# Streaming context attention over 64 heads, with a split-precision small-head attention and a re-ordered linear attention

## The chip, the cores and the metric

The kernel runs on one core of one Trainium2 chip. The metric is the time of one execution on the device in microseconds (us). The core has a matrix engine (TensorE, PE in the profile), VectorE (DVE), ScalarE (ACT), GpSimd (POOL), SyncE (SP, which issues the DMAs here) and sixteen DMA engines. Each engine runs its own instructions in order; semaphores tie them together.

## The reference

A network of four layers, each with an attention over a long context (xattn), a mixer (attn) and an ffn. `x` is 4 batches of 256 tokens of 256 channels; the context is 4 x 4096 x 256, all in f32. Cut to the blocks that the change touches:

```python
def _L0_xattn_ref(x, context, Wq, Wk, Wv, Wo, q_norm_w, k_norm_w):   # 16 heads of 16 channels
    q, k, v = heads(x @ Wq.T), heads(context @ Wk.T), heads(context @ Wv.T)
    q, k = rope(rms_norm(q, q_norm_w)), rope(rms_norm(k, k_norm_w))
    attn = softmax(einsum('bhtd,bhsd->bhts', q, k) * scale)
    return einsum('bhts,bhsd->bhtd', attn, v) @ Wo.T
# _L1_xattn_ref: the same without norm and rope, plus a bias by relative position on the scores
def _L2_ffn_ref(...):                                       # 32 heads of 8 channels, 256 tokens a batch
    q, k, v = xn @ wq, xn @ wk, xn @ wv
    o = softmax(q k^T / sqrt(8)) v @ wo + x                 # then a mixture of 8 small MLPs
def _L3_xattn_ref(x, y, ...):                               # linear attention
    q, k = softmax(heads(x @ Wq.T + bq)), softmax(heads(y @ Wk.T + bk))    # over the 16 channels
    v = heads(y @ Wv.T + bv)
    kv = einsum('bhnd,bhne->bhde', k, v)                    # sums over 4096 tokens
    out = q + (q kv) / sum(q * sum(k))
```

## The kernel before, in words

Constants: P = 128 partitions, B = 4 batches, T = 256 tokens, C = 256 channels, S = 4096 context tokens, H = 16 heads. The blocks run one after the other. Inside a block the code is written as phases: a phase gives each engine its list of instructions and ends with a barrier of all engines.

**Context attention of layers 0 and 1** (`attend_context`, L2552) runs once per batch. Per head of 16 channels, keys and queries are f32 values split into three bf16 parts each and stacked to 96 rows, so that one bf16 product gives a score at nearly f32 precision. Row 97 holds the negated maximum of a query. A head has sixteen *guards* (L2634, 128 queries x 512 keys), whose row maxima VectorE takes (L2755); `negate` (L2762), `shift` (L2648) and `place_shift` bring the maximum into row 97. Then come eight *units* of 4 x 128 keys: `scores` (L2662, four products into two banks), the exponent on ScalarE (L2863, 128x1024), and `weigh` (L2675, values times probabilities, four products in four column tiles of TensorE). `output` (L2688) folds the four tiles. TensorE's order is written out by hand: the guards of head h+1 stand between the units of head h, two or three to a unit, the first at the very start of head h. At the end of a batch the phase ends, and `output_product` (L2895, L2901) multiplies by Wo.

The 96 key rows of a head lie in DRAM once per part and are wanted in several copies. `load_keys` (L2541) brings them with three DMAs (3, 2 and 1 copies of 128 KB) into one of three slots. SP issues the load of head h+2 once the scores of head h-1, the slot's last user, are done. The same phase also makes the next batch's keys and values (`NextKeys`, in layer 0 with rope `RopeKeys`): one of sixteen steps in each head, through PSUM bank `SPARE`, with stores to DRAM from SP.

**Layer 2 ffn** (`l2_ffn`, L1782): per batch, projection of q, k, v, then 32 copies of q under a mask (`qz`), so that a 128-row product picks out 8 channels. `attend` (L1557) runs a head as scores (L1848, f32), two maxima (L1601), two exponents (L1635), transposes (L1583), values (L1855, in 32-column tiles).

**Layer 3 attention** (`l3_xattn`, L459): one phase per batch and one behind it. A pair of 128-token tiles is projected to k and v (L576, two products over 256 channels for each); VectorE adds the bias (L591), takes maximum (L597) and sum (L602) and normalises (L609), POOL subtracts (L622), and `sums` (L561) adds up k^T v with a column of ones.

Of the kernel before, what the change touches and what calls it, by code (L numbers as in the profile page):

```python
# [10 lines left out]
BF16 = mybir.dt.bfloat16  # L11
# [4 lines left out]
P = 128  # L16
B, T, C = 4, 256, 256
N = B * T
# [440 lines left out]
def l3_xattn(core):  # L459
# [4 lines left out]
    with ExitStack() as c:  # L464
# [6 lines left out]
        ek, kk = sb([P, 4, 2, C]), sb([P, 3, 2, C])  # L471
        ksmall = sb([P, 3, 2, 2, H])
        v = sb([P, 4, 2, CT, P + 1])
        kv, ks = sb([P, CT, P]), sb([P, CT, P])
        ksum = sb([P, CT])
# [52 lines left out]
        pairs = [(ch, i) for ch in range(S // KC) for i in range(CH // 2)]  # L528
        with phase(core) as (block,):
            @block.gpsimd  # L530
            def _(pool):
                nc.gpsimd.memset(v[:, :, :, :, P:P + 1], 1.0)
        for b in range(B):
            names = ["landed_even", "landed_odd", "product_ready", "k_biased", "max_done", "centred", "exp_done",
                     "sum_done", "inverted", "k_ready", "v_ready", "kv_done"]
            with phase(core, *names) as (block, landed_even, landed_odd, product_ready, k_biased, max_done, centred,
                                         exp_done, sum_done, inverted, k_ready, v_ready, kv_done):
                landed = (landed_even, landed_odd)

                h2 = lambda ap: ap.rearrange("p t (h c) -> p (t h) c", h=H)  # L540
                flat = lambda ap: ap.rearrange("p t h -> p (t h)")
                spread2 = lambda ap: flat(ap).unsqueeze(2).to_broadcast([P, 2 * H, D])

                @block.sync
                def _(sp):
                    for ch in range(S // KC):
                        if ch >= 2:

                            sp.wait_ge(product_ready, (ch - 1) * CH // 2)
                        sp.dma_start(ctx[:, ch % 2, :, :],  # L550
                                     d["ctxT"][b, :, ch * KC:(ch + 1) * KC].rearrange("(k p) n -> p k n", p=P)
                                     ).then_inc(landed[ch % 2], 16)

                @block.tensor
                def _(pe):
                    def sums(j):
                        pe.wait_ge(k_ready, j + 1)
                        pe.wait_ge(v_ready, j + 1)
                        for i in range(2):
                            for f in range(CT):  # L560
                                mm = nc.tensor.matmul(ps[:, 4 + f, 0:P + 1], kk[:, j % 3, i, f * P:(f + 1) * P],  # L561
                                                      v[:, j % 4, i, f, :], start=j == 0 and i == 0,
                                                      stop=j == len(pairs) - 1 and i == 1)
                        mm.then_inc(kv_done, 1)

                    for j, (ch, i) in enumerate(pairs):
                        if i == 0:
                            pe.wait_ge(landed[ch % 2], 16 * (ch // 2 + 1))
                        if j >= 2:
                            pe.wait_ge(k_biased, j - 1)  # L570
                            pe.wait_ge(v_ready, j - 1)
                        for t in range(2):
                            for kind in range(2):
                                out = ps[:, 2 * (j % 2) + kind, t * C:(t + 1) * C]
                                for k in range(CT):
                                    mm = nc.tensor.matmul(out, ctx[:, ch % 2, k, (2 * i + t) * P:(2 * i + t + 1) * P],  # L576
                                                          wkv[:, k, kind * C:(kind + 1) * C], start=k == 0,
                                                          stop=k == CT - 1)
                        mm.then_inc(product_ready, 1)
                        if j >= 3:  # L580
                            sums(j - 3)
                    for j in range(len(pairs) - 3, len(pairs)):
                        sums(j)

                @block.vector
                def _(dve):
                    def biased(j):
                        dve.wait_ge(product_ready, j + 1)
                        if j >= 4:
                            dve.wait_ge(k_ready, j - 3)  # L590
                        nc.vector.tensor_tensor(ek[:, j % 4], ps[:, 2 * (j % 2), :].rearrange("p (t c) -> p t c", t=2),  # L591
                                                bkv[:, 0:C].unsqueeze(1).to_broadcast([P, 2, C]),
                                                ALU.add).then_inc(k_biased, 1)
                        dve.wait_ge(k_biased, j + 1)
                        if j >= 2:
                            dve.wait_ge(centred, j - 1)
                        nc.vector.tensor_reduce(flat(ksmall[:, 0, j % 2]), h2(ek[:, j % 4]), AX.X,  # L597
                                                ALU.max).then_inc(max_done, 1)

                    def norm(j):  # L600
                        dve.wait_ge(exp_done, j + 1)
                        nc.vector.tensor_reduce(flat(ksmall[:, 1, j % 2]), h2(ek[:, j % 4]), AX.X,  # L602
                                                ALU.add).then_inc(sum_done, 1)
                        dve.wait_ge(sum_done, j + 1)
                        nc.vector.reciprocal(flat(ksmall[:, 2, j % 2]), flat(ksmall[:, 1, j % 2])).then_inc(inverted, 1)
                        dve.wait_ge(inverted, j + 1)
                        if j >= 3:
                            dve.wait_ge(kv_done, j - 2)
                        nc.vector.tensor_tensor(h2(kk[:, j % 3]), h2(ek[:, j % 4]), spread2(ksmall[:, 2, j % 2]),  # L609
                                                ALU.mult).then_inc(k_ready, 1)  # L610

                    for j in range(len(pairs)):
                        biased(j)
                        if j >= 1:
                            norm(j - 1)
                    norm(len(pairs) - 1)

                @block.gpsimd
                def _(pool):
                    for j in range(len(pairs)):  # L620
                        pool.wait_ge(max_done, j + 1)
                        nc.gpsimd.tensor_tensor(h2(ek[:, j % 4]), h2(ek[:, j % 4]), spread2(ksmall[:, 0, j % 2]),  # L622
                                                ALU.subtract).then_inc(centred, 1)

                @block.scalar
                def _(act):
                    for j in range(len(pairs)):
                        act.wait_ge(product_ready, j + 1)
                        if j >= 4:
                            act.wait_ge(kv_done, j - 3)  # L630
                        nc.scalar.copy(v[:, j % 4, :, :, 0:P], ps[:, 2 * (j % 2) + 1, :].rearrange(
                            "p (t f c) -> p t f c", t=2, f=CT)).then_inc(v_ready, 1)
                        act.wait_ge(centred, j + 1)
                        nc.scalar.activation(ek[:, j % 4, :, :], ek[:, j % 4, :, :], ACT.Exp).then_inc(exp_done, 1)
            with phase(core, "w", "num_ready", "den_ready", "rden_ready", "done") as (
                    block, w, num_ready, den_ready, rden_ready, done):
                @block.vector
                def _(dve):
                    link = chain(dve, w)
                    for f in range(CT):  # L640

                        link(nc.vector.tensor_copy(ksum[:, f:f + 1], ps[:, 4 + f, P:P + 1]))
                        link(nc.vector.scalar_tensor_tensor(out=kv[:, f, :], in0=bkv[:, C + f * P:C + (f + 1) * P],
                                                            scalar=ksum[:, f:f + 1], in1=ps[:, 4 + f, 0:P],
                                                            op0=ALU.mult, op1=ALU.add))
                        nc.vector.tensor_tensor(kv[:, f, :], kv[:, f, :], core.block16[:, :], ALU.mult)
# [910 lines left out]
def attend(core, heads, spans, score, turns, weigh, per_bank, dest):  # L1557
# [5 lines left out]
    with ExitStack() as c:  # L1563
# [3 lines left out]
        with phase(core, "scored", "max_done", "exp_done", "inv_done", "normed", "turned", "copied", "weighed",  # L1567
# [27 lines left out]
            def _(dve):  # L1595
                def maxima(i):
                    dve.wait_ge(scored, i + 1)
                    if i >= 4:
                        dve.wait_ge(exp_done, 2 * (i - 3))
# [1725 lines left out]
```

## Time and profile before

| | |
|---|---|
| median of 3 runs | 6992.88 us (6990.83 to 6993.13) |
| the profiled execution's own time | 6995.77 us |
| its span, first to last instruction | 6993.6 us |
| mean granted TensorE clock | 0.923 |
| busy: TensorE / VectorE / ScalarE / GpSimd | 5808.4 / 4067.7 / 3125.3 / 1084.1 us |
| layer 0 context attention | 214.0 to 1438.0 us |
| layer 1 context attention | 2546.5 to 3695.0 us |
| layer 2 ffn, the four batches of attention | 5782.8 to 6169.2 us |
| layer 3 context attention, the four batches | 6328.5 to 6685.0 us |

Busy time is that of instructions on an engine. TensorE's instructions overlap: a row's duration is from its start to the end of its results, so the pace of a loop is read from the distance between starts. A granted clock of 1.00 is 2.4 GHz, 0.50 is 1.2 GHz. "Idle before" names what released an engine after a wait.

### The profile page before, as it was taken

How to read it: one execution, taken by the hardware profiler on the slowest of the kernel's cores; microseconds unless marked ns; L12 is line 12 of the kernel's file. 1: busy time of each engine (PE TensorE's matmuls, PEld its weight loads, DVE VectorE, ACT ScalarE, POOL GpSimd, SP SyncE). 2: the span in 40 equal slices, each digit the busy share in tenths (PEclk: the TensorE clock that was granted, in tenths of full speed). 3: DMA queues.
4: the chain of work that ended last, by engine and by line, in shares of the span. 5: the costliest groups of instructions: out<-in, count | busy, mean ns of one | idle time of the engine just before them, and what ended most of it. 6: DMA issues, size and time to landing. Idle time of an engine off the chain costs nothing. (4 is left out here: it accounts for less than half of the span.)

```text
span 6993.6 us, 99585 instructions
## 1 busy us (share of the span) xinstructions
PE 5808.4 (83%) x34724; PEld 3229.1 (46%) x34724; DVE 4067.7 (58%) x8607; ACT 3125.3 (45%) x7764; POOL 1084.1 (16%) x1140
## 2 busy tenths in 40 slices
PE   5799898969578749999998897788877788888877
PEld 3344443424345424444445554333333575557754
DVE  5566576839521247667682332889888665525631
ACT  3465555520123225455453111889889334532211
POOL 4333232004333421001000002111100000001100
PEclk8899999979799979999998898999998899998998
DMA  3323232130388632223211113322321000031100
GB/s 117 95 80 97 80 93 68 56 113 0 123 246 258 201 98 84 80 77 89 60 49 31 33 37 104 96 88 86 94 72 49 31 7 1 1 116 50 46 16 26
DMA packets 284005, 550.46 MB, mean 79 GB/s; under 512 B 31998, under 2 KB 189572, under 8 KB 264692
## 3 DMA queue, kind: packets, MB, share of 16 engines
q1 hardware_dynamic: 265172, 494.00, 24.0%
q0 software_dynamic: 18336, 50.09, 1.9%
q8 instruction: 280, 4.59, 0.3%
q14 instruction: 217, 1.78, 0.1%
HBM read 415.25 MB, written 128.75 MB: 78 GB/s over the span
## 5 line engine op out<-in xcount | busy, mean ns | idle before, releaser
L2755 DVE TENSOR_REDUCE t<-banks 128x1 f32<-128x512 f32 x2048 | 1347.2, 687 | 361.5 <-PE banks L2634 296.3
L2863 ACT ACTIVATE t<-banks 128x1024 f32<-128x1024 f32 x1024 | 1049.6, 1025 | 700.7 <-PE banks L2662 547.6
L3094 ACT ACTIVATE t<-banks,t 128x256 f32<-128x256 f32 x2048 | 939.9, 542 | 82.2 <-DVE t L3031 60.1
L2634 PE MATMUL banks<-t 96*128 96x512 bf16 x2048 | 792.0, 395 | 134.1 <-PEq L67 79.6
L3031 DVE TENSOR_REDUCE t<-banks 128x4 f32<-128x1024 f32 x512 | 623.0, 1218 | 98.0 <-PE banks L2977 56.1
L2675 PE MATMUL banks<-t 128*17 128x256 f32 x8192 | 642.4, 385 | 16.4 <-ACT t L2831 13.5
L2662 PE MATMUL banks<-t 97*128 97x256 bf16 x4096 | 618.9, 273 | 0.0
L3094 ACT ACTIVATION_READ_ACCUMULATOR t<-banks,t 128x1 f32 x2048 | 523.4, 274 | 0.0
L2662 PEld LDWEIGHTS banks<-t 97*128 97x128 bf16 x4096 | 387.1, 98 | 221.0 <-issue 77.4
L2634 PEld LDWEIGHTS banks<-t 96*128 96x128 bf16 x2048 | 197.3, 97 | 624.5 <-DVE t L2755 421.2
L2990 PE MATMUL banks<-t 128*17 128x256 f32 x4096 | 326.1, 404 | 163.4 <-DVE t L3042 111.4
L2329 PE MATMUL banks<-xn_feat,t 128*128 128x512 f32 x640 | 357.7, 649 | 18.3 <-DMA xn_feat<-in_ctxT 14.4
L2977 PE MATMUL banks<-t 96*128 96x256 bf16 x2048 | 327.3, 285 | 51.1 <-PEq L67 24.3
L2375 POOL CAST t<-t 128x512 bf16<-128x512 f32 x144 | 88.0, 611 | 1717.1 <-DVE t L2368 1717.1
L2342 PE MATMUL banks<-t,xn_feat 128*128 128x256 f32 x1280 | 348.4, 398 | 0.0
L2977 PEld LDWEIGHTS banks<-t 96*128 96x128 bf16 x2048 | 184.7, 102 | 265.9 <-ACT t L3094 156.5
L2342 PEld LDWEIGHTS banks<-t,xn_feat 128*128 128x128 f32 x1280 | 232.0, 192 | 109.7 <-issue 65.3
L2675 PEld LDWEIGHTS banks<-t 128*17 128x17 f32 x8192 | 136.6, 95 | 298.1 <-issue 247.9
L576 PE MATMUL banks<-t 128*128 128x256 f32 x1024 | 239.6, 391 | 31.3 <-DMA t<-in_ctxT 31.3
L1275 DVE TENSOR_TENSOR t<-banks,t 128x192 f32<-128x192 f32 x127 | 45.5, 358 | 374.7 <-ACT t L1245 374.7
L1635 ACT ACTIVATE t<-banks,t 128x256 f32<-128x256 f32 (+1 forms) x384 | 171.9, 453 | 200.1 <-DVE t L1601 200.0
L1514 PE MATMUL banks<-xn_feat,t 128*128 128x512 f32 x512 | 224.7, 600 | 10.6 <-PEq L67 10.6
(436 smaller groups left out, 9253.7 us busy)
## 6 DMA issues: line engine op xcount, KB each, us to landing
t<-in_L_ffn_w SPq DMA_DIRECT2D x127, 640.0 KB, 5.8
t<-scratch_k SPq DMA_DIRECT2D x192, 384.0 KB
t<-scratch_k SPq DMA_DIRECT2D x192, 256.0 KB
scratch_k<-t SPq DMA_DIRECT2D x128, 384.0 KB, 15.4
xn_feat<-in_ctxT SPq DMA_DIRECT2D x80, 512.0 KB, 15.7
t<-in_ctxT SPq DMA_DIRECT2D x48, 512.0 KB
scratch_k<-t SPq DMA_DIRECT2D x192, 128.0 KB, 2.4
t<-scratch_k SPq DMA_DIRECT2D x192, 128.0 KB
```

The lines of the kernel that those rows point to most:

```text
L576: mm = nc.tensor.matmul(out, ctx[:, ch % 2, k, (2 * i + t) * P:(2 * i + t + 1) * P], wkv[:, k, kind * C:(kind + 1) * C], start=k == 0, sto ...
L2329: mm = self.core.nc.tensor.matmul(self.out, self.w[:, k, f * P:(f + 1) * P], self.ctx[:, c % 2, k, :], start=k == 0, stop=k == CT - 1)
L2342: mm = nc.tensor.matmul(self.v_out[:, t * C:(t + 1) * C], self.ctx[:, c % 2, k, (2 * f + t) * P:(2 * f + t + 1) * P], self.w_v[:, k, :], s ...
L2634: mm = nc.tensor.matmul(ps[:, 4 + g % 2, :], qstack[0:SHIFT, h, t * P:(t + 1) * P], kstack[0:SHIFT, slot(h), kc * KC:(kc + 1) * KC], start ...
L2662: mm = nc.tensor.matmul(out, kstack[:, slot(h), kt * P:(kt + 1) * P], qstack[:, h, :], start=True, stop=True)
L2675: mm = nc.tensor.matmul(ps[PART * j:PART * j + VW, OUT, 0:T], v[:, 4 * e + j, h, :], p[:, i % 3, j * T:(j + 1) * T], start=e == 0, stop=e ...
L2755: nc.vector.tensor_reduce(gm[:, h % 2, g // NK, g % NK:g % NK + 1], ps[:, 4 + g % 2, :], AX.X, ALU.max).then_inc(max_done, 1)
L2863: nc.scalar.activation(p[:, i % 3, :].rearrange("p (b t) -> p b t", b=2), ps[:, 2 * (i % 2):2 * (i % 2) + 2, :], ACT.Exp).then_inc(exp_don ...
L2977: mm = nc.tensor.matmul(ps[:, 2 * (i % 3) + j // 2, (j % 2) * T:(j % 2 + 1) * T], kstack[0:SHIFT, slot(h), kt * P:(kt + 1) * P], qstack[0: ...
L2990: mm = nc.tensor.matmul(ps[PART * j:PART * j + VW, OUT, 0:T], scaled[:, i % SL, j, :], p[:, i % SL, j * T:(j + 1) * T], start=e == 0, stop ...
L3031: nc.vector.tensor_reduce(nm[:, i % 4, :], ps[:, 2 * (i % 3):2 * (i % 3) + 2, :].rearrange("p b (j t) -> p (b j) t", j=2), AX.X, ALU.max, ...
L3094: nc.scalar.activation(p[:, i % SL, j * T:(j + 1) * T], ps[:, 2 * (i % 3) + j // 2, (j % 2) * T:(j % 2 + 1) * T], ACT.Exp, bias=nm[:, i % ...
```

## The change

Layers 0 and 1: the four phases become one over 64 heads (512 units). Guards run ten units ahead instead of eight: at unit e of head h stand guards 2g and 2g+1 of head (i+10)//8 with g = (i+10)%8. At e = 6 the shift of head h+1 comes first and then guards 0 and 1 of head h+2. Values of units i-3 and i-2 are taken together on odd i, with four buffers of probabilities instead of three. The next batch's keys are made at one step in six units instead of eight, over all batches' units. The product with Wo (`turn`, `apply`) stands in the stream and shares bank `SPARE` with `output` and the new keys (`claim_spare` waits until it is free). `load_keys` and the condition for issuing it are as before.

Layer 2 ffn: q and k are projected once for all batches, split into three bf16 parts and stored in DRAM (`split_small_heads`); per batch twelve DMAs build stacks of 72 rows, for the next batch during the heads of this one; scores are bf16 products on these. The two maxima become one reduction; values use 128-column blocks.

Layer 3: one phase for all batches; only k is projected, the sums are k^T times the context itself (257 columns), and Wv is applied once per batch (`turn`, `values`, `apply`). The normalising product moves from VectorE to GpSimd, the context is also loaded token-major.

```diff
+    PERIOD, PS, LAG = 6, 4, 2
+    OUTPUT = {gap(EU * (head + 1) + 3): head for head in range(HEADS - 1)}
             def _(sp):
-                for h in range(H):
-                    if h + 2 < H:
-                        if h >= 1:
-                            sp.wait_ge(qk, EU * h)
-                        load_keys(sp, keys, kstack, h + 2, slot(h + 2), k_in[(h + 2) % 3])
+                for i in range(UNITS):
+                    head, e = i // EU, i % EU
+                    if e == 0 and head + 2 < HEADS:
+                        if head >= 1:
+                            sp.wait_ge(qk, EU * head)
+                        b, h = (head + 2) // H, (head + 2) % H
+                        if h == 0:
+                            new.all_stored(sp, b)
+                        load_keys(sp, keys[b], kstack, h, (head + 2) % 3, k_in[(head + 2) % 3])
...
+                    if chunk is not None and chunk + 2 < new.chunks:
+                        new.load_chunk(sp, chunk + 2)
+                    if new_unit(i, STORE_AT) is not None:
+                        new.store(sp, new_unit(i, STORE_AT))
...
+                for i in range(UNITS + LAG):
+                    head, e = i // EU, i % EU
+                    ahead, g = divmod(i + EU + 2, EU)
+                    if i < UNITS and e == 6 and head + 1 < HEADS:
+                        negate(head + 1)
+                        place_shift(head + 1)
+                    if i < UNITS and ahead < HEADS:
+                        maxima(ahead, 2 * g)
+                    if i < UNITS and e == 0 and bias is not None:
+                        add_near(head)
+                    if i < UNITS and ahead < HEADS:
+                        maxima(ahead, 2 * g + 1)
```

```diff
 # layer 2 ffn
-                        mm = nc.tensor.matmul(bank[:, t * T:(t + 1) * T], qz[:, h, t * P:(t + 1) * P], k[:, h // 16, :],
-                                              start=True, stop=True)
+                        mm = nc.tensor.matmul(bank[:, t * T:(t + 1) * T], qstack[b % 2][0:SPLIT, h, t * P:(t + 1) * P],
+                                              kstack[b % 2][0:SPLIT, h, :], start=True, stop=True)
+            def load_stacks(sp, b, landed):
+                for r in range(3):
+                    sp.dma_start(qstack[b % 2][3 * HD * r:3 * HD * (r + 1), :, :],
+                                 d["scratch_h"][0, :, :, :, b * T:(b + 1) * T].rearrange("p d h n -> (p d) h n")
+                                 ).then_inc(landed, 16)
+                for slot in range(9):
+                    sp.dma_start(kstack[b % 2][HD * slot:HD * (slot + 1), :, :],
+                                 d["scratch_h"][1, slot // 3, :, :, b * T:(b + 1) * T]).then_inc(landed, 16)
+def split_small_heads(core, w, x, scale, dest):
...
+                    nc.vector.scalar_tensor_tensor(out=rest[:, i % 2, :], in0=ps[:, i, :], scalar=scaled(i),
+                                                   in1=parts[:, i % 4, 0, :], op0=ALU.mult,
+                                                   op1=ALU.subtract).then_inc(rest_done, 1)
+                    nc.vector.tensor_copy(parts[:, i % 4, 1, :], rest[:, i % 2, :]).then_inc(middle_done, 1)
+                    nc.vector.tensor_tensor(parts[:, i % 4, 2, :], rest[:, i % 2, :], parts[:, i % 4, 1, :],
+                                            ALU.subtract).then_inc(low_done, 1)
 # layer 3
+                    for t in range(2):
+                        for f in range(CT):
+                            mm = nc.tensor.matmul(ps[:, low_bank(b) + f, 0:C + 1], kk[:, j % 4, t, f * P:(f + 1) * P],
+                                                  y[:, g % 4, 2 * (j % 2) + t, :], start=j % PAIRS == 0 and t == 0,
+                                                  stop=j % PAIRS == PAIRS - 1 and t == 1)
```

## Rows read from the trace of the kernel before

**Rows 1.** Windows: stretch, length, busy (instructions) by engine, TensorE clock, DMA share, GB/s.
```profile
214.00:1438.00 1224.00, 1142.59 (x8400) 525.44 (x8400) 812.53 (x1476) 686.46 (x847) 323.56 (x288) 0.96 0.29 79
2546.50:3695.00 1148.50, 1092.07 (x8624) 520.52 (x8624) 826.94 (x1597) 595.36 (x678) 84.79 (x96) 0.96 0.26 74
5782.80:6169.20 386.40, 347.76 (x1632) 220.55 (x1632) 226.80 (x812) 199.44 (x657) 1.80 (x1) 0.96 0.00 1
6328.50:6685.00 356.50, 306.08 (x1568) 270.27 (x1568) 221.40 (x376) 77.88 (x128) 67.87 (x65) 0.91 0.15 48
```

**Rows 2.** Timeline (start, duration, work, idle before): a turn of heads, layer 0.
```profile
1286.51 16.37 SPq L2541 DMA_DIRECT2D t<-scratch_k  x6
...
1300.41 0.61 PE L2662 MATMUL banks<-t 97*128 97x256 bf16 x4
1301.05 1.82 SPq L2541 DMA_DIRECT2D t<-scratch_k  x3
1303.15 0.39 PE L2634 MATMUL banks<-t 96*128 96x512 bf16 x1 [0.59 <-DMA t<-scratch_k]
1303.58 0.69 DVE L2755 TENSOR_REDUCE t<-banks 128x1 f32<-128x512 f32 x1 [0.40 <-PE banks L2634]
```

**Rows 3.** Timeline: the first key load of layer 0's last batch, into idle lanes.
```profile
1185.08 3.75 SPq L2541 DMA_DIRECT2D t<-scratch_k  x6
...
1201.10 0.61 PE L2634 MATMUL banks<-t 96*128 96x512 bf16 x1 [3.02 <-DMA t<-scratch_k]
```

**Rows 4.** Windows: nine microseconds while a key load runs.
```profile
1290.00:1299.00 9.00, 8.90 (x80) 3.47 (x74) 8.10 (x13) 5.67 (x7) 0.00 (x0) 1.00 0.19 58
```

**Rows 5.** Timeline of TensorE: one unit in layer 0's last batch.
```profile
1313.40 0.39 PE L2634 MATMUL banks<-t 96*128 96x512 bf16 x1
1313.62 0.60 PE L2662 MATMUL banks<-t 97*128 97x256 bf16 x4
1314.06 0.38 PE L2634 MATMUL banks<-t 96*128 96x512 bf16 x1
1314.37 0.63 PE L2675 MATMUL banks<-t 128*17 128x256 f32 x8
1314.93 0.28 PE L2662 MATMUL banks<-t 97*128 97x256 bf16 x1
```

**Rows 6.** Timeline: negates of layer 0, two heads apart, and the last.
```profile
613.26 0.16 DVE L2762 TENSOR_REDUCE t<-t 128x2 f32<-128x16 f32 x1
...
650.11 0.16 DVE L2762 TENSOR_REDUCE t<-t 128x2 f32<-128x16 f32 x1
...
1416.59 0.17 DVE L2762 TENSOR_REDUCE t<-t 128x2 f32<-128x16 f32 x1
```

**Rows 7.** Timeline of TensorE: one head of layer 2's ffn.
```profile
5815.36 1.13 PE L1848 MATMUL banks<-t 128*128 128x256 f32 x4
5816.33 0.60 PE L1583 MATMUL banks<-ident,t 128*128 128x128 f32 x4
5816.86 1.05 PE L1855 MATMUL banks<-t 128*32 128x256 f32 x4
5817.84 0.48 PE L1848 MATMUL banks<-t 128*128 128x256 f32 x1
```

**Rows 8.** Timeline of one pair of layer 3, and its POOL group by lines.
```profile
6394.57 3.62 PE L576 MATMUL banks<-t 128*128 128x256 f32 x16
6398.03 1.05 PE L561 MATMUL banks<-t 128*128 128x129 f32 x8
6398.92 0.38 PE L576 MATMUL banks<-t 128*128 128x256 f32 x1
...
L622 POOL TENSOR_TENSOR t<-t 128x512 f32<-128x512 f32 x64 | 67.7, 1059 | 275.1 <-DVE t L597 275.1
```

**Rows 9.** Windows: queries of 512-byte pieces being loaded.
```profile
599.00:605.00 6.00, 6.00 (x44) 2.44 (x37) 4.30 (x8) 4.08 (x6) 2.49 (x2) 1.00 0.96 168
```

**Rows 10.** Windows: a stretch of layer 2 in which TensorE often stands.
```profile
5226.00:5440.00 214.00, 166.06 (x1448) 66.27 (x1444) 179.86 (x391) 208.95 (x915) 0.00 (x0) 0.87 0.15 47
```

More of the change, by code:

```diff
@@ L530, in _ @@
             @block.gpsimd
             def _(pool):
[L532 to L632, printed above, removed]
@@ L2677, in weigh, with output @@
                                               tile_position=(0, PART * j))
                     mm.then_inc(pv, 1)
[L2680 to L2686 removed]
+                def output(head):
+                    claim_spare((out_done, head + 1))
+                    pe.wait_ge(taken, head + 1)
@@ new lines, in _ @@
+                for g in range(GU):
+                    guard(0, g)
+                shift(0)
+                for g in range(4):
+                    guard(1, g)
+                for i in range(UNITS + LAG):
+                    head, e = i // EU, i % EU
+                    ahead, g = divmod(i + EU + 2, EU)
+                    if i < UNITS and e != 6 and ahead < HEADS:
+                        guard(ahead, 2 * g)
+                    if i < UNITS:
+                        scores(i)
+                    if i < UNITS and e != 6 and ahead < HEADS:
+                        guard(ahead, 2 * g + 1)
+                    if i >= LAG and i % 2 == 1:
+                        weigh(i - LAG - 1)
+                        weigh(i - LAG)
+                    if i < UNITS and e == 6 and head + 1 < HEADS:
+                        shift(head + 1)
+                        if ahead < HEADS:
+                            guard(ahead, 0)
+                            guard(ahead, 1)
+                    new_keys(i)
+                    if i in OUTPUT:
+                        output(OUTPUT[i])
+                    if i in TURN:
+                        turn(TURN[i])
+                    if i in APPLY:
+                        apply(*APPLY[i])
@@ L2749, in _ @@
+                output(HEADS - 1)
+                turn(B - 1)
+                for t in range(QT):
+                    apply(B - 1, t)
             @block.vector
@@ new lines, in new_keys @@
+                def new_keys(i):
+                    if not rope and new_unit(i, both(2)) is not None:
+                        new.take_rest(dve, new_unit(i, both(2)))
+                    if rope:
+                        for step in range(3):
+                            if new_chunk(i, 11 + step) is not None:
+                                new.refine(dve, step, new_chunk(i, 11 + step))
+                        if new_unit(i, (17, 19)) is not None:
+                            new.take_rest(dve, new_unit(i, (17, 19)))
@@ L2822, in _ @@
-                finish(H - 1)
+                for g in range(4):
+                    maxima(1, g)
+                for i in range(UNITS + LAG):
+                    head, e = i // EU, i % EU
+                    ahead, g = divmod(i + EU + 2, EU)
+                    if i < UNITS and e == 6 and head + 1 < HEADS:
+                        negate(head + 1)
[6 more added lines that the diff above has]
+                        maxima(ahead, 2 * g + 1)
+                    new_keys(i)
+                    if i in OUTPUT:
+                        finish(OUTPUT[i])
+                    if i in APPLY:
+                        add_output(*APPLY[i])
@@ new lines, in before @@
+                def before(i):
+                    if not rope and new_unit(i, both(2)) is not None:
+                        new.high(act, new_unit(i, both(2)), nc.scalar.copy)
+                    if not rope and new_unit(i, both(5)) is not None:
+                        copy_values(new_unit(i, both(5)))
+                    if rope and new_unit(i, both(2)) is not None:
+                        new.copy_product(act, new_unit(i, both(2)))
+                    if rope and new_chunk(i, 10) is not None:
+                        new.take_logs(act, new_chunk(i, 10))
@@ L2873, in _ @@
-                take(H - 1)
-            if new:
-                @block.gpsimd
-                def _(pool):
-                    for u in range(new.units):
-                        if rope and u % CT == 0:
-                            new.rotate(pool, u // CT)
-                            new.normalise(pool, u // CT)
-                        new.low_parts(pool, u)
+                for i in range(UNITS + LAG):
+                    head, e = i // EU, i % EU
+                    if i < UNITS:
+                        before(i)
+                        act.wait_ge(qk, i + 1)
+                        if bias is not None and e == 0:
+                            act.wait_ge(biased, head + 1)
+                        if i >= PS:
+                            act.wait_ge(pv, i - PS + 1)
+                        nc.scalar.activation(p[:, i % PS, :].rearrange("p (b t) -> p b t", b=2),
+                                             ps[:, 2 * (i % 2):2 * (i % 2) + 2, :], ACT.Exp).then_inc(exp_done, 1)
+                        after(i)
+                    if e == 1 and head >= 1:
+                        take(head - 1)
+                    if i in TURN:
+                        copy_turned(TURN[i])
@@ L2885, in output_product, with _ @@
+                copy_turned(B - 1)
+            @block.gpsimd
+            def _(pool):
+                for u in range(new.units):
+                    if rope and u % CT == 0:
+                        new.rotate(pool, u // CT)
+                        new.normalise(pool, u // CT)
+                    new.low_parts(pool, u)
 def output_product(core, att, attT, wo, b):
```

795 lines of the change are left out of this document (460 added, 335 removed).

## The prediction

> **What bounds the kernel now.** I read the stage windows first [rows 1]: in the two context attentions that are rebuilt (layer 0 at 214, layer 1 at 2546.5) TensorE is busy for 1142.59 of 1224.00 and 1092.07 of 1148.50 us, in layer 2's ffn for 347.76 of 386.40, in layer 3's attention for 306.08 of 356.50. So TensorE's order of work sets the pace of all four, and what is left is the edges of their four batches. Then the timeline at one turn from head to head [rows 2], since the change moves the point at which a head's keys are first needed. It shows the chain that I hold to decide: a head's last scores start at 1300.41 and SP issues the key load of the head three further on at 1301.05, .64 later (three DMAs). The load before that one went out at 1286.51, so a head lasts 14.54; the first guard on its keys runs at 1303.15, 16.64 after the issue, after .59 us of waiting for the DMA. (The row of 1286.51 counts six DMAs, as it holds both loads.) Into lanes that were idle the same load took 16.0 (issue 1185.08, guard 1201.10, which had waited 3.02 us for it) [rows 3]. So it is not traffic that makes it long: while it runs, the DMA share is .19 and 58 GB/s are moved [rows 4]. Today the guard comes one head and some 2.1 us behind the issue, so a head of 14.5 us just hides it. Next the unit loop [rows 5] and the length of heads from their negates [rows 6]; for the other stages TensorE's loops [rows 7, 8].
>
> **Layers 0 and 1.** A unit now is guard .22, scores .44, guard .31, values .56, together 1.53 us [rows 5]. Taking values of two units together spares one change of operand kind: the guard after scores then costs .22 for .31, and a second group of eight behind a first some .43 for .56. That is an estimate, with 0 and .56 as its ends; I take .22 for each pair, .9 for a head. A head without new keys then needs 16 x .22 + 8 x .44 + 4 x 1.08 + 1.2 (shift and output, an estimate) = 12.6 us of TensorE.
>
> But the guards move from 8 units ahead to 10. The load of head h+2 still goes out when the last scores of head h-1 are done, and its first guard now stands at unit 6 of head h, ahead of that head's last scores in TensorE's order. Everything behind a waiting guard waits as well. So one head's last scores release a load, the load releases the guard, and the guard the next head's last scores: a ring. Its period is .64 (scores to issue) + 16.0 (load) + 1.4 (guard to maximum .43, the maximum .69 [rows 2], next guard .22, and .06 between them), that is 18.04 us, with 16.3 for the load under other traffic 18.34. It is longer than the 12.6 of TensorE and longer than today's 14.5. In heads with new keys TensorE has more to do: two such heads of layer 0 take 36.84 us, 18.42 each [rows 6], of which some 4.2 is new-key work (against 8 x 1.53 and 1.9 for the turn); spread over 6 units for 8 it is 5.6 a head, so 18.42 - .9 + 1.4 = 18.9, a little over the ring. In layer 1 TensorE's mean is 1092.07/64 = 17.1 a head [rows 1], so 17.1 to 17.9 after the change, under the ring: I take 18.4.
>
> Layer 0: 39 us until the load of head 3 goes out (16.0 for head 1's keys, one head of 18.9, 4 to fill the guards' lead, an estimate); 36 heads with new keys at 18.9 = 680; 24 without at 18.1 = 434; 17.4 from the last load to the last scores behind it; then head 62 at some 13 and head 63 with its tail at 18.6 (today 21.4 from the last negate at 1416.59 to the stage's end at 1438.00 [rows 6], shift and product in it). Sum 1203 against 1224.00: -21. What pays the ring is the batch edges: today 1224.00 - 48 x 18.42 - 16 x 14.54 leaves 107 us for four of them, of which three go. Layer 1: 36.5 + 36 x 18.4 + 24 x 18.1 + 49 = 1182 against 1148.50: +33. Together +12.
>
> SP is passed too: its stores and chunk loads now stand between key loads in unit order. A store that waits for POOL's low parts would hold the next key load behind it; they are placed at least one unit behind the work that they wait for, so I price this at nothing; each us of lateness there costs 36 us in a layer.
>
> **Layer 2 ffn.** TensorE's head is scores .97, transposes .53, values .98: 2.48 us [rows 7]. Scores become two bf16 products of 256 columns; four of them take .44 [rows 5], so .22, and .09 for the change of kind: .31. Transposes and values keep their columns. So 1.82, taken as 1.85; DVE (one maximum for two) and ACT stay under that at some 1.5. Four batches of 32 x 1.85 + 8 (today 96.6 - 79.4 = 17 of edge; the masked copies of queries and the projections go) = 270. What comes new, once: eight units of 512 columns with three DVE steps of about .69 each [rows 2], 16.6, with the first product and the last store 25.5; values for all tokens, 8 x .97 and its drain, 11.5; and the first load of the stacks, 2.36 MB in pieces of 512 bytes, uncovered. Such pieces moved at 168 GB/s [rows 9], so 14 us; at the 58 GB/s of a load on few lanes [rows 4] 41. I take 30, nearer the slower end as it too is cut into few rows. The later loads lie beside 67 us of a batch. Sum 337 against 386.40: -49 (from -65 to -38).
>
> **Layer 3.** A pair is sixteen projection passes 3.46 and eight passes for sums .89: 4.35 [rows 8]. After it: eight for the keys alone 1.73, and eight of 257 columns for 129, at the .216 of a pass of 256: 1.74. So 3.47; 64 pairs take 222. POOL now has two products of 1.06 a pair [rows 8], 2.1, still inside 3.47; DVE loses one of four. The edges, now 356.5 - 278 = 78 us over four phases, become 3.5 start, 9 for three turns between batches, 4 for the clock rising, 9 of stalls on loads (a chunk is twice the bytes) and 19 of drain, estimates: 45. Sum 267 against 356.50: -89, between -70 and -100.
>
> **Sum.** +12 - 49 - 89 = -126 from the profiled execution's 6995.77 (span 6993.6 and 2.2 around it; the median of the runs is 6992.88, 2.9 lower): 6870, and I say 6871.
>
> **Rivals.** *The loads stay hidden* (A): if the keys arrive before unit 6, the stream runs at TensorE's pace, 13.2 to 13.6 a plain head and 17.9 to 19 with new keys: layer 0 22 + 36 x 19 + 28 x 13.2 + 9 = 1085, layer 1 1056 by the same sum with 17.9 and 13.6. That is -232 in place of +12, with the rest 6625. For it speaks only that a guard today waits no more than .59; against it that it waits at all, at a place two units later [rows 2]. Chance .10. In between, a load some 1 us shorter when the stores are spread (B): 120 x 1 = 120, 6750; .08.
>
> *The clock falls in the ring* (C, slower). With the ring TensorE stands some 5 us in each plain head. In a stretch of layer 2 where it is busy for 166.06 of 214.00 us the granted clock is .87, that is about a quarter of the time at 1.2 GHz instead of 2.4 [rows 10]; where it is busy throughout it is 1.00 [rows 4]. If the clock in plain heads falls to .65, their 12.6 us of work become 19.4, and with the guard's 1.4 the period 20.8 for 18.1: 48 x 2.7 = 130; heads with new keys at .9 take 1 us more, 72: 7071. It costs the whole gain from 1.05 us a head over 120 heads. Against it: even today's batch edges with TensorE idle leave these stages a clock of .96 [rows 1], and while a part of the head's work lies beside the load, a slower unit costs nothing. Chance .11. The Trainium skill (TensorE: Matmul & The Clock Gate, section "HAM oscillation — how this bites in real kernels") tells of a loop in which a DMA wait ahead of every burst sets the clock back each time; by that this rival would be the result, and it is the rule that speaks most against the change.
>
> *The gains of layers 2 and 3 don't come* (D): a stack load longer than its batch, or POOL at over 1.7 us beside DVE, bring back 2.48 a head or 4.35 a pair: some 50 to 100 lost, 6920 to 6970; .09.
>
> **How the numbers follow.** The forecast has .62 and its own range is 6800 to 6930: the ring at 17.6 to 18.6 is 60 us to either side, the stack load and layer 3's edges 15 to 20. With D, and B in part, 6735 to 6985 holds 8 in 10; A and C lie outside. Within 0.2% (14 us, which a measurement can't tell from no change) is .04, slower .11 (C, with a little of D), faster .85.
>
> **What would show it.** In the changed kernel's waits: TensorE's guards waiting for the key DMA some 4 to 5 us in each plain head, issue to guard 16 us; negates 18 us apart in both layers, in the last batch too (A: 13 to 14); the granted clock of these stages above .9 (C: below .85). Stage lengths near 1203, 1182, 337 and 267; ffn heads 1.85 apart, layer 3's pairs 3.47. The prediction is wrong if the last batches' heads are shorter than 15 us, or if a ring is there but set by another wait.

## The result

The changed kernel takes 7004.82 us (median of 18 runs, 6988.3 to 7016.95) against 6992.51 (18 runs, 6986.3 to 6996.46): a ratio of 1.0017, interval 1.0010 to 1.0024. It is 12 us slower where 122 us less were forecast. Its profiled execution took 6988.3 us (span 6986.5), 16 below its median.

The stage windows of the changed kernel (columns as in [rows 1]): layer 0's and layer 1's context attention, layer 2's ffn in two parts (what is done once, then the four batches), layer 3's attention, and a stretch of layer 0's last batch.

```profile
212.90:1489.00 1276.10, 1126.91 (x8400) 551.57 (x8400) 806.13 (x1473) 687.42 (x845) 322.29 (x288) 0.93 0.28 76
2597.00:3880.00 1283.00, 1108.47 (x8624) 554.05 (x8624) 814.82 (x1593) 596.84 (x677) 84.65 (x96) 0.94 0.22 66
5964.00:6028.90 64.90, 24.02 (x64) 14.06 (x65) 17.74 (x34) 4.80 (x9) 7.35 (x1) 0.70 0.45 85
6028.90:6265.30 236.40, 222.47 (x1279) 171.82 (x1280) 178.93 (x525) 192.07 (x641) 0.00 (x0) 0.92 0.22 31
6430.20:6672.20 242.00, 237.99 (x1103) 207.44 (x1104) 173.50 (x307) 42.39 (x68) 132.86 (x128) 0.99 0.44 136
1258.80:1468.40 209.60, 171.12 (x1332) 74.77 (x1324) 125.28 (x233) 94.08 (x100) 0.00 (x0) 0.85 0.13 39
```

Against [rows 1]: TensorE has less to do in layer 0 (1126.91 for 1142.59) and yet the stage is 52 us longer; layer 1 is 134 longer. Layers 2 and 3 give back 85 and 114. That the total comes out near the kernel before is a coincidence of the two. The forecast had 1203, 1182, 337 and 267; measured are 1276, 1283, 301 and 242. These four misses (+73, +101, -36, -25) add up to +113: the forecast of 6870 then becomes 6983, against the 6988.3 of this execution.

One head of layer 0's last batch in the changed kernel, from TensorE's and SP's timelines (start, duration, work, idle before; the first row runs on into the next load and so counts four DMAs):

```profile
1344.52 19.35 SPq L2672 DMA_DIRECT2D t<-scratch_k  x4
1344.85 1.91 PE L2833 MATMUL banks<-t 128*17 128x256 f32 x16
...
1349.18 1.06 PE L2833 MATMUL banks<-t 128*17 128x256 f32 x16
...
1357.71 0.60 PE L2804 MATMUL banks<-ident,t 128*1 128x128 f32 x4
...
1360.50 0.61 PE L2790 MATMUL banks<-t 96*128 96x512 bf16 x2 [2.19 <-DMA t<-scratch_k]
...
1361.68 0.61 PE L2790 MATMUL banks<-t 96*128 96x512 bf16 x1 [0.57 <-DVE t L2926]
1362.08 1.06 PE L2818 MATMUL banks<-t 97*128 97x256 bf16 x4
...
1363.17 0.70 SPq L2672 DMA_DIRECT2D t<-scratch_k  x1
```

This is the ring: a load goes out at 1344.52; the guard on it runs at 1360.50, 15.98 later, released by the key DMA; 1.58 later come the last scores, and 1.09 after these starts the next load, 18.65 after the first. The wait stands in the view of waits for that batch too (engine, line, what it waited for: us in total, times, longest):

```profile
PE banks L2790 <- DMA t<-scratch_k: 27.1, 11, 3.6
```

The negates of the changed kernel, by line (first and last start): heads with new keys in layer 0's second batch, then heads without, in its last. That is 120.2/6 = 20.03 us and 245.9/13 = 18.92 us a head, where [rows 6] have 18.42 and [rows 2] 14.54.

```profile
L2933 DVE TENSOR_REDUCE t<-t x7: 160/163/170, 669.5 to 789.7; 128x2 f32<-128x16 f32 x7
...
L2933 DVE TENSOR_REDUCE t<-t x14: 170/170/171, 1222.5 to 1468.4; 128x2 f32<-128x16 f32 x14
```

### The profile page after: what moved, and what is told of

It reads as the page before. It is cut to its first block and busy times, and to the rows that moved or that the text cites. A ratio compares the mean times of both kernels' runs of the same rounds, so it can differ in the third digit from the quotient of the medians.

```text
span 6986.5 us, 97375 instructions
## 1 busy us (share of the span) xinstructions
PE 5643.3 (81%) x33972; PEld 3192.0 (46%) x33972; DVE 3974.2 (57%) x8285; ACT 3088.4 (44%) x7694; POOL 1151.2 (16%) x1204
## 5 line engine op out<-in xcount | busy, mean ns | idle before, releaser
L2790 PE MATMUL banks<-t 96*128 96x512 bf16 x2048 | 816.0, 407 | 339.1 <-DMA t<-scratch_k 138.3
L2818 PE MATMUL banks<-t 97*128 97x256 bf16 x4096 | 649.7, 283 | 1.2 <-ACT t L3055 1.0
L2833 PE MATMUL banks<-t 128*17 128x256 f32 x8192 | 583.5, 406 | 0.0
L2818 PEld LDWEIGHTS banks<-t 97*128 97x128 bf16 x4096 | 404.9, 101 | 270.2 <-issue 97.9
L3178 PE MATMUL banks<-t 128*17 128x256 f32 x4096 | 327.2, 405 | 155.0 <-DVE t L3230 102.7
L2833 PEld LDWEIGHTS banks<-t 128*17 128x17 f32 x8192 | 195.4, 100 | 273.5 <-issue 164.1
L1242 PE MATMUL banks<-t 96*128 96x256 f32 x508 | 143.6, 405 | 89.6 <-DVE t L1350 89.6
```

What stands on the lines that cost most here:

```text
L2790: mm = nc.tensor.matmul(ps[:, 4 + g % 2, :], q[0:SHIFT, h, t * P:(t + 1) * P], kstack[0:SHIFT, head % 3, kc * KC:(kc + 1) * KC], start=Tru ...
L2818: mm = nc.tensor.matmul(out, kstack[0:ROWS, head % 3, kt * P:(kt + 1) * P], qstacks[head // H % 2][0:ROWS, head % H, :], start=True, stop= ...
L2833: mm = nc.tensor.matmul(ps[PART * j:PART * j + VW, OUT, 0:T], values[head // H % 2][:, 4 * e + j, head % H, :], p[:, i % PS, j * T:(j + 1) ...
L3178: mm = nc.tensor.matmul(ps[PART * j:PART * j + VW, OUT, 0:T], scaled[:, i % SL, j, :], p[:, i % SL, j * T:(j + 1) * T], start=e == 0, stop ...
```

## The experiments

Two theories stood after this. *Ring*: the key load, released by a head's last scores and awaited ahead of the next head's last scores, sets the period. *Pace*: the stream's own order on TensorE (new keys closer together, values in pairs, the turn) sets it, and the late load is incidental. A third question was how much the clock adds. Layer 0's heads without new keys are called plain.

**Each half alone.** `e1` takes layer 2's ffn and layer 3's attention from the kernel before, `e2` layers 0 and 1.

```diff
 # e1, in the changed kernel          # e2, in the kernel before
-l3_xattn, attend, l2_ffn: changed    -l3_xattn, attend, l2_ffn: as before
+l3_xattn, attend, l2_ffn: as before  +l3_xattn, attend, l2_ffn, split_small_heads: changed
```

> Only layers 0 and 1 are changed; layer 2's ffn and layer 3's attention are as before. By both theories of the stream (the ring of key loads sets its period; or TensorE's own pace with the new keys closer together does) the loss lies in these two stages, 52 us in layer 0 and 134 us in layer 1 by the two profiles: 7165 to 7200. If the stages of layers 2 and 3 lost or gained by what happens before them, it is not the sum of the parts.

> Only layer 2's ffn and layer 3's attention are changed. The two profiles show 83 us less in the one and 106 less in the other: 6795 to 6815, against 6855 that the prediction's terms (-49 and -89) would give. Faster than both kernels in either case.

Measured: 7182.25 us for layers 0 and 1 alone (ratio 1.0271, 1.0254 to 1.0288), 6800.93 for layers 2 and 3 alone (0.9727, 0.971 to 0.9743). +191 and -191: the halves add up to nothing, where the two together measured +12, and the loss lies wholly in the stream.

**A faster load.** In `e3` and `e4` a key load is six DMAs of one copy each.

```diff
     for part, (first, count) in enumerate(K_RUNS):
-        src = keys[part, h * D:(h + 1) * D, :].unsqueeze(0).to_broadcast([count, D, S])
-        sp.dma_start(kstack[first * D:(first + count) * D, slot, :], src).then_inc(landed, 16)
+        for copy in range(count):
+            rows = (first + copy) * D
+            sp.dma_start(kstack[rows:rows + D, slot, :], keys[part, h * D:(h + 1) * D, :]).then_inc(landed, 16)
```

> The changed kernel, with each key load issued as six DMAs of one copy (16 rows of keys each) instead of three of 3, 2 and 1 copies. If few lanes make the load long, it now takes 5 to 8 us. Ring theory: then the guards find their keys, heads fall to TensorE's pace (13 to 14.5 us without new keys, 17.5 to 19 with them), the stages to some 1090 and 1070, and the time to 6570 to 6640. Pace theory (TensorE's order in the stream, not the load, sets 20 us): guards stop waiting, heads with new keys stay at 19.5 to 20, only the last batches shorten: 6850 to 6960. If the load's length is not a matter of lanes, it stays at 16 us and the time at 7005.

> The kernel before, with the same six DMAs for a key load. There the guards waited .6 us in fourteen heads at most and 3 us at each batch's start, so both theories expect little: 6960 to 6990.

Measured: 6784.11 us for `e3` (0.9705, 0.9689 to 0.9722) and 6930.31 for `e4` (0.9912, 0.9896 to 0.9929). The DMA list of `e3` has the new loads (size each, median us to landing), and its negates answer to the two lines above:

```profile
t<-scratch_k SPq DMA_DIRECT2D x1152, 128.0 KB, 4.6
...
L2934 DVE TENSOR_REDUCE t<-t x7: 159/163/171, 640.3 to 760.6; 128x2 f32<-128x16 f32 x7
...
L2934 DVE TENSOR_REDUCE t<-t x14: 169/170/171, 1158.5 to 1353.5; 128x2 f32<-128x16 f32 x14
```

Each theory holds for its own heads. Plain heads fall from 18.92 to 195.0/13 = 15.00 us: the ring set them. Heads with new keys stay at 120.3/6 = 20.05: the ring had nothing to do with those, and I had given them 18.9. Their pace lies in the stream's order, but closer steps and the turn were not tested apart. The ring theory's 6570 to 6640 and the pace theory's 6850 to 6960 are both missed. The same loads in the kernel before make plain heads 195.8/14 = 13.99:

```profile
L2763 DVE TENSOR_REDUCE t<-t x15: 169/170/171, 1174.5 to 1370.3; 128x2 f32<-128x16 f32 x15
```

So with the load out of the way the stream's plain head is a whole microsecond longer than that of the order it replaced. The same two stretches, `e3` and then `e4`, by windows (columns as in [rows 1]), and what TensorE waited for in that of `e3`:

```profile
1158.50:1353.50 195.00, 173.33 (x1580) 81.67 (x1572) 146.01 (x276) 111.87 (x119) 0.00 (x0) 1.00 0.31 50
1174.50:1370.30 195.80, 192.96 (x1678) 83.53 (x1677) 160.86 (x292) 118.30 (x127) 0.00 (x0) 1.00 0.34 54
```

```profile
PE banks L2791 <- DVE t L2927: 10.8, 23, 0.6
PE banks L2791 <- issue: 7.4, 13, 0.6
```

The stream gives TensorE less to do, 13.33 us a head for 13.78, but in it TensorE stands 1.67 us a head for .20. Of this .83 is for VectorE's maxima. Another .57, once in each head and put down to "issue", lies between the shift and the first guard, which the code lets run only when VectorE has copied the shift.

The expectation for `e4` was too small: besides the .5 us of each plain head, the first keys of each batch come earlier (the gap between the negates on either side of layer 0's batch edges falls by 7 to 10 us). And of the 69 us between the two profiled executions some 37 lie in the stages of layers 0 and 1: layer 2's context attention, which uses `load_keys` too, takes 8 less, and some 26 lie ahead of the stages, whose first guards come behind a key load as well (layer 0's runs at 202.6 for 214.4).

**The ring cut by order alone.** `e5` keeps the slow loads and moves three guards (0 and 1 of unit 6, 2 of unit 7) from ahead of a head's last scores to behind them, where guard 3 stands already. The expectation spoke of two.

```diff
-                    if i < UNITS and e != 6 and ahead < HEADS:
+                    if i < UNITS and e < 6 and ahead < HEADS:
                         guard(ahead, 2 * g)
                     if i < UNITS:
                         scores(i)
-                    if i < UNITS and e != 6 and ahead < HEADS:
+                    if i < UNITS and e < 6 and ahead < HEADS:
                         guard(ahead, 2 * g + 1)
+                    if i < UNITS and e == 7 and ahead < HEADS:
+                        for first in range(4):
+                            guard(ahead, first)
...
                         shift(head + 1)
-                        if ahead < HEADS:
-                            guard(ahead, 0)
-                            guard(ahead, 1)
```

> The changed kernel with its slow three-DMA key loads, but guards 0 and 1 of head h+2 stand behind the last scores of head h instead of ahead of them (unit 7 instead of unit 6). Nothing else moves. Ring theory: the last scores no longer wait for the load, the ring is cut, and heads without new keys fall from 18.9 to 15 to 16.5 us (two in a row share one load's slack); with 24 such heads in each layer, 6840 to 6930. If the load's length is the cause whatever the order, they stay at 18.9 and the time at 7005. Heads with new keys stay at 19.5 to 20.5 by the pace theory, and fall below 19 if the ring set them.

Measured: 6903.63 us (0.9877, 0.9857 to 0.9897). Plain heads of layer 0: 242.8/15 = 16.19 us.

```profile
L2933 DVE TENSOR_REDUCE t<-t x16: 169/170/171, 1194.9 to 1437.7; 128x2 f32<-128x16 f32 x16
```

With the same three DMAs the head is 2.7 us shorter; what closed the ring was the place of these guards. Some waiting is left: over this stretch the guards still wait for the key DMA by 9.0 us in eight waits, and its later heads alternate between 14.9 and 17.3 to 18.7. Heads with new keys rose to some 20.8, past the 20.5 of the expectation: the ring had not set them.

**The clock in the ring.** `e6` puts ten spare products ahead of the wait for the keys, in the last batches.

```diff
+                    if g == 0 and head >= H * (B - 1) + 2:
+                        for _ in range(10):
+                            nc.tensor.matmul(ps[:, 5, :], qstacks[(head - 1) // H % 2][0:SHIFT, (head - 1) % H, 0:P],
+                                             kstack[0:SHIFT, (head - 1) % 3, 0:KC], start=True, stop=True)
                     if g == 0 and head >= 1:
                         pe.wait_ge(k_in[head % 3], 16 * KEY_DMAS * keys_loads(head))
```

> The changed kernel with ten spare 512-column products on TensorE ahead of the wait for the keys, in heads 50 to 63 only (the last batch), so that TensorE does not stand idle there before the guard. If the clock that falls in the wait makes the ring longer, a head of layer 0's last batch goes from 18.9 to 18.2 to 18.4 us (scores behind the guard 1.40 instead of 1.67 us, scores to issue .63 instead of .97) and the granted clock of that stretch from .85 to over .95. If the clock is not in the ring, heads stay at 18.9. The time moves by 20 us at most.

Measured: 6979.11 us (one run). Its window over the last batch, the negates, and TensorE ahead of one guard (line 2784 is the spare work, line 2794 the guards):

```profile
1254.00:1464.00 210.00, 184.06 (x1499) 83.07 (x1498) 129.57 (x245) 99.31 (x105) 0.00 (x0) 0.97 0.14 42
```

```profile
L2937 DVE TENSOR_REDUCE t<-t x14: 169/170/170, 1225.9 to 1465.2; 128x2 f32<-128x16 f32 x14
```

```profile
1339.63 2.33 PE L2784 MATMUL banks<-t 96*128 96x512 bf16 x10
1341.80 0.59 PE L2794 MATMUL banks<-t 96*128 96x512 bf16 x2
```

The granted clock goes from .85 to .97 and a head from 18.92 to 239.3/13 = 18.41. Averaged over the guards of heads 50 to 63 of layer 0, the ring's parts were load 16.26, guard to scores 1.67, scores to the next issue .95; with the spare work they are 16.30, 1.43 and .67. So the clock costs half a microsecond a head, all of it in TensorE's part of the ring. Layer 1's last batch says the same, 19.1 and 18.4. The time itself says less: one run, 26 us under the changed kernel's median where 20 at most were expected, and 9 under its fastest run.

**The pairing of values.** `e7` is `e3` with single values, `e10` the changed kernel with single values.

```diff
-                    if i >= LAG and i % 2 == 1:
-                        weigh(i - LAG - 1)
-                        weigh(i - LAG)
+                    if i >= LAG:
+                        weigh(i - LAG)
```

> The changed kernel with six DMAs for a key load, and the values of each unit taken by themselves again (unit i-2 at unit i). If taking two units together starves VectorE's maxima (guards wait for them .4 to .6 us at three places of a head), heads without new keys fall from 14.98 to 14.0 to 14.5 us in layer 0 and those with new keys stay or fall a little: 6730 to 6780. If the pair saves what the prediction gave it (.9 us a head), the time rises by up to 100: 6790 to 6890.

> The changed kernel with the slow three-DMA loads, and the values of each unit taken by themselves. Ring theory: heads without new keys are set by the load and stay at 18.7 to 19.1 us though the same edit was worth .4 and .8 us a head where loads are fast; only start, end and the edges between heads with and without new keys can move: 6985 to 7010. If the pairing's stalls add to the ring's period, those heads fall by .4 to .8: 6965 to 6985.

Measured: 6743.01 us for `e7` (0.9647, 0.9631 to 0.9663), 41 less than `e3`; 6995.03 for `e10` (0.9999, 0.9990 to 1.0009). The plain heads of `e10` stand at 284.1/15 = 18.94 (the first line), those of `e7` at 14.55 in layer 0 (negates from 1152.3 to 1341.4, 189.1/13) and 15.27 in layer 1, against 15.00 and 16.08 in `e3`. The turn of a head in `e3` shows where TensorE stands (the second fence):

```profile
L2932 DVE TENSOR_REDUCE t<-t x16: 169/170/171, 1190.7 to 1474.8; 128x2 f32<-128x16 f32 x16
```

```profile
1306.74 0.39 PE L2791 MATMUL banks<-t 96*128 96x512 bf16 x1 [0.39 <-DVE t L2927]
1306.97 0.60 PE L2819 MATMUL banks<-t 97*128 97x256 bf16 x4
1307.41 0.38 PE L2791 MATMUL banks<-t 96*128 96x512 bf16 x1
1307.72 1.06 PE L2834 MATMUL banks<-t 128*17 128x256 f32 x16
1308.71 0.61 PE L2819 MATMUL banks<-t 97*128 97x256 bf16 x4
1309.25 0.60 PE L2805 MATMUL banks<-ident,t 128*1 128x128 f32 x4
1310.41 0.59 PE L2791 MATMUL banks<-t 96*128 96x512 bf16 x2 [0.57 <-issue]
1311.58 0.39 PE L2791 MATMUL banks<-t 96*128 96x512 bf16 x1 [0.57 <-DVE t L2927]
```

A pair does take TensorE .99 (1307.72 to 1308.71), .22 less than I had for two single groups with their change of kind. But it keeps the guards away from VectorE, and at the next guards TensorE waits for maxima (.39, .57). With single values these waits fall from 10.8 to 5.7 us over 13 heads, while the .57 behind the shift stays. That is as much as still parts 14.55 from `e4`'s 13.99 in layer 0, but no run took it out. Taken by itself the pairing loses .45 us a head in layer 0 and .8 in layer 1, and where the ring sets the head it is not seen at all.

**Versions that beat both.** `e8` is `e2` with the six DMAs. `e9` has layer 0 as the stream of `e7`, layer 1 by batches as before, and all the rest of `e8`.

```diff
-        if not by_key:
+        if rope:
             attend_context(core, keys, values, qstacks, queries_of, kstack, tiles, wo, coming)
             return
...
+            else:
+                attend_batch(core, keys[b], values[b % 2], q97[b % 2], k97, slot, tiles, att, coming, following)
```

> Layers 0 and 1 as before, layers 2 and 3 changed, key loads as six DMAs. If the two gains add (-61 of the six DMAs on the kernel before, -190 of layers 2 and 3): 6730 to 6750, and faster than the stream with fast loads (6784), so the stream itself loses some 45 us. If layers 2 and 3 gave their time for another reason than their own work, above 6770.

> The best of each: layer 0 as the stream with single values, layer 1 by batches as before, layers 2 and 3 changed, key loads as six DMAs. By the stage lengths of the runs so far layer 0's stream takes 27 us less than its four batches with the same loads, layer 1's stream 28 more than its four: 6705 to 6725, faster than all kernels so far. If the stages depend on one another (the clock that a stage inherits), 6725 to 6745.

Measured: 6741.84 us (0.9647, 0.9631 to 0.9663) and 6715.92 (0.9606, 0.9593 to 0.9620). Stage lengths from a stage's first guard to the next block's first product, us:

| | before | changed | `e4` before, fast loads | `e3` stream, fast loads | `e7` and single values |
|---|---|---|---|---|---|
| layer 0 | 1245 | 1298 | 1211 | 1190 | 1182 |
| layer 1 | 1170 | 1305 | 1167 | 1228 | 1195 |

With fast loads and single values the stream gains 28 us in layer 0 and loses 28 in layer 1. `e9` keeps the gain alone and is 26 us faster than `e8`. In layer 1 the plain heads of `e7` are even with those of `e4` (15.27 and 15.26); the heads with new keys, 19.8 for 16.92, are where it loses, for a reason that was not tested.

## Why the prediction was wrong

**The ring is there, where it was put.** Guards waited for the key DMA in plain heads, by 27.1 us in eleven waits, 2.5 each and not the 4 to 5 of the forecast. Its period was mis-sized: 18.04 forecast, 18.92 measured in layer 0's last batch. The load was 16.26 for 16.0 (the lanes of [rows 3] were not idle: its row counts two key loads), guard to scores and scores to issue 2.62 for 2.04. Most of the .6 is the clock, which I had kept for rival C and left out of the sum; `e6` takes out .52 of it. Rival C had the mechanism and a price of 2.7 a head, five times too high; the ring hides most of a slower TensorE, as the argument against that rival said. The rule that I had cited from the Trainium skill (TensorE: Matmul & The Clock Gate, section "HAM oscillation — how this bites in real kernels") describes what the trace shows: behind the wait sixteen passes of values take 1.91 us (1344.85) where later ones in the same head take 1.06 (1349.18).

**The step that failed worst is TensorE's pace.** I summed a plain head at 12.6 us and took the heads with new keys to be 18.9 and 18.4, just over the ring. They are 20.05 and 20.12. TensorE's instructions were nearly as long as I had them; what I put at nothing, without a reason, is the time in which it stands and waits for the other engines. Heads with new keys by windows, layers 0 and 1 of the changed kernel:

```profile
669.50:789.70 120.20, 113.30 (x833) 58.97 (x833) 80.80 (x146) 74.07 (x98) 53.62 (x49) 1.00 0.37 101
2651.40:2771.60 120.20, 110.06 (x850) 58.32 (x846) 78.58 (x153) 59.46 (x71) 14.10 (x16) 0.99 0.31 91
```

That is 18.88 and 18.34 us of work a head, the 18.9 and 18.4 of the forecast, and 1.15 and 1.69 of standing. The kernel before stands 1.08 us in eight such heads of layer 0 (146.32 busy of 147.40). Plain heads with loads out of the way take 15.00: 13.33 of work for 12.6, and 1.67 of standing. The waits of the first of these windows account for 6.3 of its 6.9 us of standing:

```profile
PE banks L2790 <- issue: 2.3, 4, 0.6
PE banks L2472 <- ACT t L2605: 1.1, 2, 0.6
PE banks L2790 <- DMA t<-scratch_k: 1.1, 2, 0.6
PE banks L2844 <- ACT t L2596: 0.8, 2, 0.4
PE banks L2804 <- DVE t L2933: 0.6, 2, 0.3
PE banks L2790 <- DVE t L2926: 0.4, 2, 0.2
```

Half of it is at the guard behind the shift (issue and DMA; with fast loads it is 3.4 us of issue there), the rest where the new values and `output` wait for ScalarE to empty the bank that they share, and for VectorE. That is read from the trace; no run takes these waits out.

The saving of .9 for pairs was the wrong sign; `e7` has it at -.45 and -.8. Two bounds of zero and .56 a pair didn't reach below nothing. So the 72 heads with new keys cost 36 x 1.15 + 36 x 1.72 = 103 us over the forecast, and the 48 plain ones, which the sum had at 18.1 (.82 over in layer 0, about 1.0 in layer 1), some 44. Of the 174 that the two stages missed by, the last 27 are at the ends of the two stages and in irregular heads about the batch edges; I did not take those apart.

**SP, which I had priced at nothing, was no large part of it.** In the six heads of 669.5 to 789.7 SP waited 45.3 us for POOL's low parts before its stores, but TensorE's guards waited only 1.1 us for keys there, and with fast loads (`e3`) such heads are no shorter.

**The gains of layers 2 and 3 were under-priced.** A head of layer 2's ffn takes 1.53 and 1.72 us by turns, not 1.85, and a pair of layer 3 the 3.46 that was forecast (3.47), from TensorE's timelines:

```profile
6101.02 0.38 PE L1973 MATMUL banks<-t 72*128 72x256 bf16 x2
6101.39 0.66 PE L1661 MATMUL banks<-ident,t 128*128 128x128 f32 x4
6101.88 1.03 PE L1980 MATMUL banks<-t 128*128 128x256 f32 x4
6102.74 0.38 PE L1973 MATMUL banks<-t 72*128 72x256 bf16 x2
```

```profile
6541.12 1.89 PE L569 MATMUL banks<-t 128*128 128x256 f32 x8
6542.85 1.90 PE L584 MATMUL banks<-t 128*128 128x257 f32 x8
6544.58 1.67 PE L569 MATMUL banks<-t 128*128 128x256 f32 x7
```

Against [rows 7] the scores of a head went from .97 to .23 to .37, and the values from .98 to .86, for which I had no change. Whether the wider blocks bring it or the bf16 scores behind them was not tested. What layer 2 does once took 64.9 us for the 67 of the forecast. Layer 3's edges are 242 - 222 = 20, not 45.

**The rivals.** Loads made quick (`e3`) gave 6784, not rival A's 6625, since its plain heads of 13.2 us were the same sum of instructions; and 21 of the 205 us between the two profiled executions lie outside the two stages. Rival D did not happen: the gains came in full, and 61 us more. The range missed because each case in it rested on the same pace.

## What to carry to other kernels

When a buffer is refilled on the last use by one loop and the first use of the refill stands ahead of that last use in an in-order engine, the transfer's whole length becomes part of the loop's period (16.3 of 18.9 us here); look for such a ring whenever work is moved earlier, and cut it by moving the consumer behind the releasing instruction or by making the transfer shorter. A head in which two engines pass work to and fro is not priced by the sum of one engine's instructions: take the whole head from the trace, and give an edit that groups an engine's work a bound below nothing, since the partner starves meanwhile. And time unrelated changes apart: here a gain of 191 us hid a loss of 191.

## What the runs showed of the hardware

A load of 768 KB took 16.3 us from its issue to the guard that waited for it as three DMAs of 3, 2 and 1 copies. It lands some 7.4 to 8.2 us after its issue as six DMAs of sixteen rows in most of the 68 loads of `e3` whose landing the profile has, up to 11.8 in a few. The same bytes move; only how they are cut into DMAs differs. That was not in my sum at all: I had taken 16.0 as given, and it was worth 61 us on the kernel before. The Trainium skill (DMA: Bandwidth & Descriptors, section "Why a DMA increments its semaphore by 16 and not by 1") says that a DMA uses the largest number of engines, up to 16, that divides the slowest dimension, not counting one of size 1, on both sides. With 3 copies slowest that is three engines; the share of .19 in [rows 4] is three sixteenths, and the trace agrees.

With a wait of 2.5 us for keys in each head (27.1 us in eleven), TensorE's granted clock over layer 0's last batch is .85; without that wait (`e3`) it is 1.00, and with 2.3 us of spare products ahead of it (`e6`) .97.
